# A fused transformer block: q and k two steps sooner, saved in two transfers per batch, scores ahead of the older transposes

### Which function is being tuned?

```python
# B = 16 sequences, L = 256 tokens, H = 256 channels, 16 heads of 16, Dff = 1024, all float32
def adaln(x, c, Wss, bss):
    s, sh = split(linear(silu(c), Wss, bss), 2)
    return (1 + s)[:, None] * layernorm(x) + sh[:, None]
h = adaln(x, cond, Wss1, bss1)
q, k, v = heads(linear(h, Wqkv, bqkv))
scores = q @ k.T / sqrt(16) + attn_mask + attn_bias
scores = where(key_padding, big_neg, scores)
x = x + linear(softmax(scores) @ v, Wproj, bproj)
h2 = adaln(x, cond, Wss2, bss2)
return x + linear(gelu(linear(h2, Wmlp1, bmlp1)), Wmlp2, bmlp2)
```

### What does the change do?

- q and k: the q products of batch b+2 move from step 7 to step 5 of batch b, their split to step 6, the k products of batch b+2 from step 1 of the next batch to step 7, with their split at the next step 0. The v products, the transposes of x, the layer norm and its parts move with them.
- The save: two transfers per batch, one for q and one for k, of both tiles and both parts (8 before). The DRAM layout and the order of the weights' columns change so that the partitions are written straight. The padding rows are loaded before the wait for the save.
- TensorE in each step: `scores(b, s)` before the transposes of pair s - 3.
- The set-up: batch 0's h is made whole with its shift, so q and k of batch 0 take the plain bias; the products of shift and weights come after the q, k and v products of batch 0, in fp32r parts; the second modulation and its v bias move into batch 0; the k products of batch 1 are made ahead of batch 0.

```diff
-    parts = nc.dram_tensor("qk_parts", (B, 2, 4, D, HALF, S), F32, kind="Internal").ap()
+    parts = nc.dram_tensor("qk_parts", (B, 4, 2, D, HALF, S), F32, kind="Internal").ap()
...
-            def save_parts(b, x0, j):
-                for part in range(x0, x0 + 2):
-                    sp.dma_start(parts[bass.ds(b, 1), j, part].rearrange("o d h n -> (o h) d n"),
-                                 qk[:, part, j].bitcast(F32)).then_inc(parts_saved[j], 16)
+            def place_pads(b, t):
+                for half in range(2):
+                    row = 64 * half + 3 * D
+                    sp.dma_start(stack[row:row + 1, t, 1].bitcast(F32),
+                                 pad_scores[bass.ds(b, 1)].unsqueeze(1).to_broadcast([1, HALF // 2, S])
+                                 ).then_inc(stack_loaded[t], 16)
+            def save_side(b, x0):
+                sp.dma_start(parts[bass.ds(b, 1), x0:x0 + 2].rearrange("o x j d h n -> (o d h) (x j) n"),
+                             qk[:, x0:x0 + 2].rearrange("p x j n -> p (x j) n").bitcast(F32)).then_inc(parts_saved, 16)
+            def load_half(b, t):
+                for half in range(2):
+                    heads = slice(4 * half, 4 * half + 4)
+                    for r, sides in ((0, slice(Q_HI, K_HI + 1)), (1, slice(Q_HI, K_LO + 1, 2)), (2, slice(Q_LO, K_HI + 1, 2))):
+                        row = 64 * half + r * D
+                        src = parts[bass.ds(b, 1), sides, t, :, heads].rearrange("o x d m n -> d (o x) (m n)")
+                        sp.dma_start(stack[row:row + D, t].rearrange("d s m n -> d s (m n)").bitcast(F32),
+                                     src).then_inc(stack_loaded[t], 16)
+            def next_stack(b):
+                sp.wait_ge(q_split, 2 * b + 2)
+                sp.nop(nofuse=True)
+                save_side(b, Q_LO)
+                sp.wait_ge(k_split, 2 * b + 2)
+                sp.nop(nofuse=True)
+                save_side(b, K_HI)
                 for t in range(2):
+                    sp.wait_ge(scores_ready, UNITS * (b - 1) + HALF * (t + 1))
+                    sp.nop(nofuse=True)
+                    place_pads(b, t)
+                    if t == 0:
+                        sp.wait_ge(parts_saved, 32 * b)
+                        sp.nop(nofuse=True)
+                    load_half(b, t)
...
+            def split_first_h():
+                dve.wait_ge(x_transposed, 1)
+                dve.wait_ge(mod_ready, 1)
+                for t in range(CT):
+                    dve.tensor_scalar(hT[:, t], job_y[:, t], mod[:, t, 0:1], mod[:, CT + t, 0:1],
+                                      ALU.mult, ALU.add).then_inc(first_modulated, 1)
+                dve.wait_ge(first_modulated, 2)
+                dve.tensor_copy(hT_hi[:], hT[:]).then_inc(h_rounded, 2)
+                dve.wait_ge(h_rounded, 2)
+                dve.tensor_tensor(hT_lo[:], hT[:], hT_hi[:].bitcast(F32), ALU.subtract).then_inc(h_split, 1)
...
             pe.wait_ge(wqkv_split, 4)
-            pe.wait_ge(mod_sum, 1)
-            bias_products(0, 4, qk_bias_products)
             pe.wait_ge(h_split, 1)
             for t in range(CT):
                 for side, ps, done in ((0, scores_ps, q_products), (1, trans_ps, k_products)):
                     products(ps[t][:, 0], qk_products(side, t)).then_inc(done, 1)
-            transpose_x(1)
             pe.wait_ge(wqkv_split, 5)
             v_tiles(0, job_x)
-            modulation(1, ld_wss2)
-            bias_products(4, 6, v_bias_products)
+            transpose_x(1)
+            pe.wait_ge(shift_split, 1)
+            pe.wait_ge(mod_sum, 1)
+            bias_products(0, 4, qk_bias_products)
             q_tiles(1)
-            pe.wait_ge(b_proj_ready, 3)
-            pe.wait_ge(mod_sum, 2)
-            pe.wait_ge(qkv_bias_ready, 2)
+            pe.wait_ge(v_evacuated, 1)
+            k_tiles(1, job_x)
...
             def batch(b, prev=True, prev2=True, nxt=True, nxt2=True, chunk=None):
                 for s in range(PAIRS):
+                    scores(b, s)
                     if s >= 3:
                         transpose_scores(b, s - 3)
                     elif prev:
                         transpose_scores(b - 1, s + 5)
-                    scores(b, s)
                     if s == 0 and prev:
                         attend(b - 1, 0)
                     if s == 0 and prev2:
                         transpose_attn(b - 2)
+                    if s == 0 and not prev:
+                        pe.wait_ge(qkv_bias_sum, 1)
+                        modulation(1, ld_wss2)
                     if s == 1 and nxt:
-                        k_tiles(b + 1)
+                        v_tiles(b + 1, job_y)
                     if s == 2 and prev2:
                         project(b - 2)
-                    if s == 3 and nxt:
-                        v_tiles(b + 1, job_y)
+                    if s == 4 and not prev:
+                        pe.wait_ge(mod_sum, 2)
+                        bias_products(4, 6, v_bias_products)
+                    if s == 3 and nxt2:
+                        pe.wait_ge(v_evacuated, b + 2)
+                        transpose_x(b + 2)
...
                     if s == 4 and prev:
                         attend(b - 1, 1)
                     if s == 5 and nxt2:
-                        pe.wait_ge(v_evacuated, b + 2)
-                        transpose_x(b + 2)
...
+                        q_tiles(b + 2)
                     if s == 6 and prev:
                         transpose_o(b - 1)
                     if s == 7 and nxt2:
-                        q_tiles(b + 2)
+                        k_tiles(b + 2, job_y)
```

More of the change, by code:

```diff
@@ L86, in build_block @@
         qkv_bias = sb("qkv_bias", [P, 6, B])
+        shift_hi = sb("shift_hi", [P, CT, B], F32R)
+        shift_lo = sb("shift_lo", [P, CT, B], F32R)
+        table_ready = sb("table_ready", [P, 1])
         b_proj_row = sb("b_proj_row", [P, H])
@@ L137, in build_block @@
         w2_raw = result[:]
-        wss_raw = shifted[:, 0:4].rearrange("p a b c -> p (a b c)").rearrange("p (l t n) -> p l t n", l=2, t=CT)
+        wss_raw = [w[:, 0:2].rearrange("p a b c -> p (a b c)").rearrange("p (t n) -> p t n", t=CT)
+                   for w in (shifted, more_probs)]
         wqkv_raw = shifted[:, 4:7].rearrange("p a b c -> p (a b c)").rearrange("p (t n) -> p t n", t=CT)
@@ L169, in build_block @@
         b_proj_ready = sem("b_proj_ready")
-        qk_bias_products, v_bias_products, qkv_bias_ready = (sem(n) for n in (
-            "qk_bias_products", "v_bias_products", "qkv_bias_ready"))
+        qk_rows_ready, shift_rounded, shift_split = (sem(n) for n in ("qk_rows_ready", "shift_rounded", "shift_split"))
+        qk_bias_products, v_bias_products, qkv_bias_sum, qkv_bias_ready = (sem(n) for n in (
+            "qk_bias_products", "v_bias_products", "qkv_bias_sum", "qkv_bias_ready"))
+        first_modulated = sem("first_modulated")
         x_transposed, h_modulated, h_rounded, h_split = (sem(n) for n in (
@@ L178, in build_block @@
         stack_loaded = [sem(f"stack_loaded{j}") for j in range(2)]
-        parts_saved = [sem(f"parts_saved{j}") for j in range(2)]
+        parts_saved = sem("parts_saved")
+        first_saved = [sem(f"first_saved{j}") for j in range(2)]
         scores_ready, maxed, shift_done, transposed, exp_done, attended = (sem(n) for n in (
@@ L245, in load_stack @@
[L245 to L256, removed]
@@ L258, in next_stack @@
-            def next_stack(b):
-                for x0, split in ((Q_LO, q_split), (K_HI, k_split)):
[L260 to L270, removed]
@@ L271, in _ @@
-            sp.wait_ge(pad_saved, 16)
-            load_stack(0, first=True)
+                    place_pads(b, t)
[3 more added lines that the diff above has]
+                    load_half(b, t)
+            sp.wait_ge(pad_saved, 16)
+            place_pads(0, 0)
+            place_pads(0, 1)
+            for j in range(2):
+                for x0, split in ((Q_LO, q_split), (K_HI, k_split)):
+                    sp.wait_ge(split, j + 1)
+                    sp.dma_start(parts[0, x0:x0 + 2, j].rearrange("x d h n -> (d h) x n"),
+                                 qk[:, x0:x0 + 2, j].bitcast(F32)).then_inc(first_saved[j], 16)
@@ L273, in _ @@
+            for t in range(2):
+                sp.wait_ge(first_saved[t], 32)
+                load_half(0, t)
             load_x(3)
+            load_x(4)
             next_stack(1)
-            with sp.Fori(1, B - 3) as b:
-                load_x(b + 3)
+            with sp.Fori(1, B - 4) as b:
+                load_x(b + 4)
                 next_stack(b + 1)
+            next_stack(B - 3)
             load_w2(1)
@@ L344, in batch @@
                     shift_unit(b, u)
-                    if u == 11 and nxt3:
+                    if u == 6 and nxt3:
                         rstd(b + 3)
@@ L366, in _ @@
             act.dma_start(cnd, cond).then_inc(ld_cond, 16)
[L367 to L372, removed]
```

(116 more changed lines are left out.)

116 lines of the change are left out of this document (55 added, 61 removed).

### Where does the old version spend its time?

The page is one execution under the profiler, slowest core; times in us unless marked ns, Lnnn a source line. Parts: engine busy times, 40 slices in busy tenths (PEclk is TensorE's granted clock), DMA queues, the critical chain, the costliest instruction groups (busy, mean ns, idle before and its releaser), DMA issues.

```text
span 602.6 us, 19571 instructions
## 1 busy us (share of the span) xinstructions
PE 537.8 (89%) x6323; PEld 467.9 (78%) x6323; DVE 429.6 (71%) x1643; ACT 307.2 (51%) x654; POOL 316.0 (52%) x320
## 2 busy tenths in 40 slices
PE   4937889889989989989889999688999999999998
PEld 4926667667767767767767767567999999999998
DVE  4446778788888888888888888656666676676564
ACT  2404567567567567567567567465334224224330
POOL 1326887777777777787787788782112112111200
PEclk9957899999999999999999999899999999999999
DMA  8185576876875875776876774500000100000010
GB/s 298 55 160 123 124 129 127 135 124 127 134 128 126 131 128 128 129 132 128 125 132 129 127 137 117 80 21 1 18 17 17 35 17 17 17 35 17 17 36 35
DMA packets 39401, 56.02 MB, mean 93 GB/s; under 512 B 5258, under 2 KB 32204, under 8 KB 39372
## 3 DMA queue, kind: packets, MB, share of 16 engines
q1 hardware_dynamic: 38672, 54.84, 46.0%
q10 hardware_dynamic: 700, 0.82, 0.5%
HBM read 34.63 MB, written 20.99 MB: 92 GB/s over the span
## 4 chain that ended last, share of the span: by engine, by line
PE 57%; DMA 17%; SPq 10%; DVE 8%; issue 5%; ACT 1%; ACTq 1%; DVEq 0%; POOL 0%
DMA stack<-qk_parts 11%; PE attn_ps L948 6%; DMA qk_parts<-qk 6%; PE trans_ps L932 5%; PE attn_ps L867 5%; PE attn_ps L866 5%; PE attn_ps L868 5%; SPq L255 5%; PE scores_ps L916 4%; DVE shifted L696 3%; SPq L248 3%; PE scores_ps L866 3%; PE scores_ps L867 3%; PE scores_ps L868 3%; PE trans_ps L866 3%
## 5 line engine op out<-in xcount | busy, mean ns | idle before, releaser
L313 POOL TENSOR_TENSOR shifted<-shifted,row_max 128x512 f32<-128x512 f32 x256 | 261.1, 1044 | 91.8 <-DVE row_max L696 91.5
L696 DVE CUSTOM_DVE_ANT_0 shifted<-scores_ps,bias 128x256 f32<-128x256 f32 x512 | 186.3, 420 | 76.2 <-PE scores_ps L916 76.1
L932 PE MATMUL trans_ps<-ident,shifted 64*128 64x64 f32 x2048 | 91.7, 230 | 17.2 <-issue 17.1
L932 PEld LDWEIGHTS trans_ps<-ident,shifted 64*128 64x128 f32 x2048 | 74.9, 139 | 41.2 <-issue 33.7
L308 POOL TENSOR_TENSOR ln_rs<-ln_ve,minus_half 128x2 f32<-128x2 f32 x32 | 22.3, 698 | 119.6 <-DVE ln_ve L575 119.6
L433 ACT ACTIVATE probs_t<-trans_ps 128x512 f32<-128x512 f32 x128 | 69.4, 595 | 27.1 <-PE trans_ps L932 25.5
L916 PE MATMUL scores_ps<-stack 49*128 49x256 f32 x512 | 63.9, 324 | 19.7 <-DMA stack<-qk_parts 15.9
L433 ACT ACTIVATE more_probs<-trans_ps 128x512 f32<-128x512 f32 x128 | 69.5, 600 | 19.0 <-PE trans_ps L932 18.9
L395 ACT ACTIVATE hT<-job_y,mod 128x256 f32<-128x256 f32 x32 | 16.4, 564 | 103.6 <-PE job_y L875 103.6
L866 PE MATMUL attn_ps<-w_hi,gelu_hi 128*128 128x256 f32 x240 | 67.7, 282 | 0.0
L867 PE MATMUL attn_ps<-w_lo,gelu_hi 128*128 128x256 f32 x240 | 66.5, 277 | 0.0
(11 more groups left out here) (153 smaller groups left out, 1307.5 us busy)
## 6 DMA issues: line engine op xcount, KB each, us to landing
stack<-qk_parts SPq DMA_DIRECT2D x192, 128.0 KB
qk_parts<-qk SPq DMA_DIRECT2D x128, 128.0 KB
tokens<-in_x_dram SPq DMA_DIRECT2D x16, 256.0 KB, 5.0
out_dram<-result SPq DMA_DIRECT2D x15, 256.0 KB, 2.1
probs_t<-in_L_cond_Wmlp_dram SPq DMA_DIRECT2D x1, 1024.0 KB, 8.5
result<-in_L_cond_Wmlp_dram SPq DMA_DIRECT2D x4, 256.0 KB, 5.9
stack<-pad_scores SPq DMA_DIRECT2D x64, 4.0 KB
shifted<-in_L_cond_Wqkv_dram SPq DMA_DIRECT2D x1, 768.0 KB, 6.6
```

Source lines behind the costliest of these rows:

```text
L313: pool.tensor_tensor(s, s, row_max[:, u, :].unsqueeze(2).to_broadcast([P, 2, S]), ALU.subtract).then_inc(shift_done, 1)
L696: dve.tensor_tensor_reduce(out=shifted[:, u % 8, qt], in0=scores_ps[SCORE_BANKS[u]][:, qt], in1=bias[:, qt], scale=1.0, scalar=-FLT_MAX, o ...
L932: last = pe.transpose(trans_ps[half][:, k, (2 * kt + qt) * 64:(2 * kt + qt + 1) * 64], shifted[rows, 2 * (p % 4) + k, qt, kt * P:(kt + 1) ...
```

### What were the times without the change?

| what | before |
|---|---|
| median of 3 runs | 604.55 us (604.23 to 606.45) |
| the profiled execution: its own time, its span | 604.42 us, 602.6 us |
| PE, PEld busy | 537.8 us (89%), 467.9 us (78%) |
| DVE, ACT, POOL busy | 429.6, 307.2, 316.0 us |
| DMA packets, MB | 39401, 56.02 |

### What was predicted before the run?

Attention was taken as bound by a loop through DRAM, afterwards by TensorE's order. 604.5 less 17 us in attention and 6 in the set-up, MLP unchanged, gave 581.5; predicted 582 us, between 573 and 594 in 8 cases of 10.

### Faster or slower?

New time over old: 0.9576, so faster.

| what | before | after |
|---|---|---|
| median of the timed executions | 604.51 us | 580.78 us (576.19 to 586.92) |
| ratio after/before | | 0.9576, 95% interval 0.9509 to 0.9642 |
| profiled execution: its own time, its span | 604.42, 602.6 us | 576.19, 574.4 us |
| first scores of batch 0 start at | 42.40 us | 34.97 us |
| last scores of batch 15 start at | 399.00 us | 368.18 us |

The start times are those of the score matmuls in TensorE's timeline; the period is the distance from one step 0 to the next, averaged over ten batches (before: (335.90 - 111.21) / 10; after: (307.45 - 97.75) / 10). One of the four executions after the change, 586.92 us at a mean granted clock of 0.962, counts as a slow one, so the ratio and its interval are taken from the other three (median 579.35 us), while the median of 580.78 us is that of all four.

The account below looks back on a forecast made before the run.

Parts of the forecast that it names:

- the trip through DRAM set the period: Steady attention: k's split ends at 277.2, then save, issue and stack load take until 290.8 us; batches start 22.75 us apart.
- the lead takes it off the path: Steady attention: k split about two steps sooner, leaving the load some 11 us for about 9; TensorE's order becomes the limit.
- 1.92 us of idle would shrink to 0.7: TensorE per batch: idle of 0.63, 0.74 and 0.55 us; the stack's wait and most of h's go, about 0.7 stays.
- a period of 21.5 us: Steady attention: the batch period becomes about 21.5 us, down from 22.75, with about 0.7 us of idle left.
- The wait of the transposes for the exponentials in step 4: TensorE, step 4: this wait stays, as only about 0.9 us of work lies between two groups of transposes.
- the dangers: In-order VectorE and ScalarE queues: k products wait 0.7 us, transposes 0.9 more; period above 22.9, time about 608; slower 0.03.
- The own work: TensorE's work per batch without idle: 22.75 - 1.92, about 20.8 us.
- the 0.63 us for the stack: TensorE's idle per batch waiting for the stack, expected to go.
- Attention was forecast at 17 us: Attention: 14 batches at about 1.2 us each give 17 us.
- The set-up at 6 us: Set-up before batch 0's scores: a gain of about 6 us, with the load's 5.79 us staying.
- 6.99 - 2 + 2.5: Set-up: bias products leave the path, 6.99 us; whole h costs VectorE some 2 more; four saves fewer, some 2.5 less.

### Why the time was forecast well and one of its reasons was not right

The forecast was 582 us, the measured median 580.78 us against 604.51 us before, ratio 0.9576 (0.9509 to 0.9642).

**Main cause.** Of the 28.2 us that the profiled executions differ by, 7.4 us come from the set-up and 23.4 us from the attention, and 2.6 us are given back in the MLP. The attention was held by two limits at once. One was the trip of q and k through DRAM: k's split ended 8.9 us into a batch, and from there it took 13.9 us to the next batch's scores, which fixed the period, 22.47 us on average. In each of the ten batches TensorE waited 0.55 to 0.98 us for the stack. Right behind it stood TensorE's own queue, with waits of 0.74 us before the transposes of step 6 and 0.55 us for the low part of h. The two saves with the padding rows sent early and the new DRAM layout took 0.92 us off the period (22.47 to 21.55 with the old steps and order kept; 593.68 us, the new set-up included). The scores ahead of the transposes took off another 0.96 us (to 20.59; 577.26 us). The lead of q and k then added 0.38 us (to 20.97; 580.78 us). So the 1.50 us that the change gains per batch are 0.92 + 0.96 - 0.38. The split of the sum depends on the order in which the parts are put in.

**That the trip through DRAM set the period: right.** With the stack's load held back to step 5 and all else kept, the period went to 26.8 us and the time to 662.01 us; some 2.8 us of each batch are the half clock that followed the longer wait. With the old steps, eight saves and late padding rows but scores first, the period was 22.6 to 22.7 us in batches at the full clock, no better than before the change, and 23.6 us on average; the time was 616.32 us.

**That the lead takes it off the path: this step failed.** The forecast put the end of the loop down to k being split two steps sooner. With the jobs put back into their old steps and the rest kept, the kernel took 577.26 us, its period was 20.59 us, and TensorE had no wait for the stack of more than 0.06 us. The shorter trip was enough, if only just: 11.7 us from split to scores. The lead very likely would have been enough as well: with eight saves again (padding rows still early) the changed kernel kept its period (20.96 us) and took 581.88 us, with the stack landing 1.9 us or more before its scores. Having both gains nothing in the period: the lead costs 0.38 us. The forecast weighed neither the early padding rows nor the save's fewer issues in steady attention.

**That 1.92 us of idle would shrink to 0.7, a period of 21.5 us: the idle was right in sum, TensorE's own work was mis-sized.** The period is 20.97 us. It holds 0.60 us of idle, but not where it was expected. The wait of the transposes for the exponentials in step 4, put at 0.7 us, is 0.10 us, and 0.12 us stand before the scores of that step; the two groups of transposes start 276.57 - 274.60 = 2.0 us apart. A wait that the forecast named only among the dangers did form: 0.37 us of the k products for the split of q. The own work was put at 22.75 - 1.92 = 20.8 us, and it is 20.97 - 0.60 = 20.4. The 1.92 counted the 0.63 us for the stack that stand ahead of the batch that was read; the wait inside this batch is the one at its end, before the change:

```profile
291.06 0.51 PE L916 MATMUL scores_ps<-stack 49*128 49x256 f32 x4 [0.98 <-DMA stack<-qk_parts]
```

With it the idle is 0.98 + 0.74 + 0.55 = 2.27 us and the own work 22.75 - 2.27 = 20.5, before the change as after it. The gain per batch was also taken from this one batch of 22.75 us, where ten batches average 22.47. The order of scores and transposes had no term in the sum. Undone by itself it costs 0.59 us per batch, 592.51 instead of 580.78 us. The waits of that kernel suggest why, though no run shows it apart: when the scores come last in a step, a wait of the transposes (0.44 and 0.21 us) also holds up VectorE's work on the scores, and the split of q that the k products wait for comes later (0.59 us of wait instead of 0.37). Attention was forecast at 17 us and gave 23.4, of which 14 batches at 1.50 us are 21.0 and the rest lies in the first and last batches.

**The set-up at 6 us: right in the main, 7.4 us.** The first scores start at 34.97 instead of 42.40 us, and the 6.99 us of products of weights and shift are gone from the chain of waits. The terms of the forecast, 6.99 - 2 + 2.5, add up to 7.5 and not to 6. One of them was mis-sized: the saves of batch 0 were to give 2.5 us, and from the start of the first save to what stands behind the saves in the chain of waits it is 25.68 - 22.70 = 3.0 us instead of 32.46 - 28.62 = 3.8 us. From there to the last load of the half it is 3.2 instead of 3.9 us, as the padding rows no longer stand between the loads; that had no term. All this was read from the two traces and not tried by itself.

**Why the sum came out so close.** Set-up and attention together gave 30.8 us where 23 were forecast. 2.6 us went in the MLP. The other 4.6 us lie between executions: the profiled one, 576.19 us, was the fastest of the four, and the median is 580.78. A gain sized too small on one side, and on the other the slower MLP and executions slower than the profiled one, nearly cancelled: that the median came within 1.2 us of the forecast is luck. The range is wide enough for any of the four executions (576.19 to 586.92 us).

**Where the spread between executions may come from.** The mean granted clock of three executions of the changed kernel was 0.968 (582.21 us), 0.979 (579.35 us) and 0.982 (576.19 us). In two traces that differ only in the number of saves, these are the windows of 45 to 55 us (busy time of each engine, granted clock, DMA share, GB/s), first of the changed kernel, then of the one with eight saves:

```profile
45.00:55.00 10.00, 8.53 (x116) 7.99 (x114) 9.25 (x42) 6.41 (x14) 9.10 (x10) 0.96 0.68 125
```

```profile
45.00:55.00 10.00, 9.92 (x82) 9.17 (x79) 6.54 (x33) 4.10 (x8) 7.82 (x9) 0.50 0.64 113
```

Batch 0 took 22.2 us in the first and 27.0 us in the second, batch 1 19.6 and 21.2, and each of the twelve batches after them within 0.1 us of the same. These two batches make 6.4 us where the spans differ by 6.6; what is left, 0.5 us more in the set-up, 1.8 less in the last two batches and 1.6 more behind them, nearly cancels. That the unprofiled executions differ for the same reason fits their clocks but was not seen.

### What carries over to other kernels?

When one engine idles little and yet everything repeats with a fixed period, look in the chain of waits for a loop and add up its length: here 13.9 of 22.5 us were a trip through DRAM, although TensorE waited less than 1 us per batch for it. Such a loop can be shortened or started sooner, and one of the two can be enough; the second may only put new jobs into tight places, so try each part by itself before keeping it. A loop and an engine's queue that are nearly equal hide each other's gains: the new order was worth 0.96 us per batch once the trip was short and nothing while it was long.

### What did the runs show of the hardware?

- **A wait can cost more than its length.** In the kernel whose first load of the stack was held back to step 5, after 3.46 us of idle TensorE did the next 6 us of work at the 1.2 GHz level (attend 3.64 us, against 1.93 at 2.4 GHz), and the cost came back in each batch, 2.8 us of 27.1. Shorter waits did it too, and their length alone did not decide: in the kernel with the old steps, eight saves and late padding rows attend took 3.03 us in a batch that began after 1.75 us of idle, and 1.93 us in one that began after 1.88 us. The Trainium skill, "TensorE: Matmul & The Clock Gate", section "HAM oscillation — how this bites in real kernels", describes a loop whose waits for transfers put the clock down again in every turn; by that rule the kernel with the load held back would run each batch's start at the lower level, and the trace agrees.
- **Four times the bytes, less than twice the time to land.** In the new DRAM layout and with the old steps, saves of 512 KB took 2.9 us from issue to landing at the least, and the 128 KB save in the chain of waits of the kernel with eight saves 1.72 us. With the lead, where loads of the stack run beside the saves, the medians are 5.7 us for 512 KB and 3.9 us for 128 KB. The Trainium skill, "DMA: Bandwidth & Descriptors", section "Anatomy of one DMA — SWDGE (gpsimd) path", puts most of a transfer's fixed part down to the receipt of the last write and not to the size; these saves go out by another queue than that section's, and their times agree with it so far that of the 2.9 us of a large save 1.7 are there with a quarter of the bytes.
- **The same 128 KB, a shorter issue and landing.** In the old DRAM layout a 128 KB save of k took SyncE 0.61 us to issue and landed 3.05 us after its issue began; in the new one, with eight saves and the old steps, it was 0.33 and 1.72 us. The layout was not put back by itself, so that it is the cause is not shown, nor how much of the 0.92 us per batch is due to it.
- **Not explained:** the loop of the MLP, whose code is the same, runs 1.2% slower at a full granted clock. In the window of 480 to 530 us TensorE does 434 matmuls before the change and 429 after it, and 428 or 429 in the six experiments. Over the 203.6 us behind the last scores 1.2% are 2.4 of the 2.6 us given back. No run was made on it.

```profile
480.00:530.00 50.00, 50.00 (x434) 50.00 (x433) 34.12 (x80) 15.77 (x40) 8.01 (x8) 1.00 0.07 26
```

```profile
480.00:530.00 50.00, 50.00 (x429) 50.00 (x428) 32.40 (x76) 18.86 (x49) 8.84 (x10) 1.00 0.06 21
```
